# Eight-core attention and gated FFN: the last two slots put in another order

**Trace summary.** The page is one execution under the profiler, slowest core; times in us unless marked ns, Lnnn a source line. Parts: engine busy times, 40 slices in busy tenths (PEclk is TensorE's granted clock), DMA queues, the critical chain, the costliest instruction groups (busy, mean ns, idle before and its releaser), DMA issues.

```text
span 882.8 us, 17129 instructions; the slowest of 8 cores (878.7 to 882.8 us)
## 1 busy us (share of the span) xinstructions
PE 817.8 (93%) x5162; PEld 431.0 (49%) x5162; DVE 497.6 (56%) x1092; ACT 604.7 (68%) x1281; POOL 206.1 (23%) x172
## 2 busy tenths in 40 slices
PE   0598996999999999999999999999999999998986
PEld 0353543464554546464554546464555546443554
DVE  4426355556566657556556657656556656353544
ACT  0266883777777777777777777777777777788410
POOL 1000023131304123131304113131304113131350
PEclk9889997999999999999999999999999999999998
DMA  9922720031221212030221313021121202020202
GB/s 179 219 42 78 138 97 12 3 113 43 77 80 49 108 49 109 1 132 26 78 79 49 109 49 108 1 104 53 68 89 49 108 1 109 1 86 12 96 1 96
DMA packets 12887, 63.99 MB, mean 72 GB/s; under 512 B 2048, under 2 KB 3584, under 8 KB 6144
## 3 DMA queue, kind: packets, MB, share of 16 engines
q1 hardware_dynamic: 10752, 55.69, 18.1%
q0 software_dynamic: 2048, 7.21, 5.0%
HBM read 49.39 MB, written 16.78 MB: 75 GB/s over the span
## 4 chain that ended last, share of the span: by engine, by line
PE 83%; issue 6%; ACT 5%; DMA 3%; DVE 2%; POOL 1%; ACTq 0%; POOLq 0%; DVEq 0%; SPq 0%
PE ps_x L491 14%; PE ps_o L531 13%; PE ps_m L508 12%; PE ps_m L628 12%; PE ps_o L533 11%; PE ps_m L598 6%; PE ps_m L580 6%; ACT s_E L1279 4%; PE ps_m L561 2%; DMA s_x<-xn 2%; PE ps_m L544 2%; PE ps_m L633 1%; DMA s_xg<-xn 1%; DVE s_h1g L960 1%; PE ps_m L647 0%
## 5 line engine op out<-in xcount | busy, mean ns | idle before, releaser
L1279 ACT ACTIVATE s_E<-ps_x 128x1024 bf16<-128x1024 f32 x512 | 520.3, 1021 | 193.9 <-PE ps_x L493 193.0
L531 PE MATMUL ps_o<-s_E,s_vs 128*128 128x512 bf16 x512 | 195.7, 382 | 1.3 <-DVE s_vs L877 1.2
L533 PE MATMUL ps_o<-s_E,s_vs 128*128 128x512 bf16 x512 | 194.5, 380 | 0.0
L508 PE MATMUL ps_m<-s_wv,s_h1T 128*128 128x512 bf16 x512 | 123.5, 382 | 1.5 <-DVE s_vr L859 1.5
L440 POOL TENSOR_TENSOR s_xsq<-s_x 128x1024 f32<-128x1024 f32 x16 | 30.3, 1895 | 402.4 <-DVE s_x L1010 402.4
L628 PE MATMUL ps_m<-s_h,s_wwt 128*128 128x256 bf16 x960 | 123.2, 275 | 0.0
L491 PE MATMUL ps_x<-s_qn,s_ks 64*128 64x512 bf16 x256 | 97.1, 379 | 8.8 <-ACT s_E L1279 8.8
L628 PEld LDWEIGHTS ps_m<-s_h,s_wwt 128*128 128x128 bf16 x960 | 91.2, 99 | 26.7 <-issue 13.2
L491 PE MATMUL ps_x<-s_qn,s_kn 64*128 64x512 bf16 x256 | 99.7, 390 | 3.0 <-ACT s_E L1279 2.2
L1279 ACT ACTIVATION_READ_ACCUMULATOR s_E<-ps_x 128x1 f32 x512 | 102.2, 200 | 0.0
L493 PE MATMUL ps_x<-s_qn,s_ks 64*128 64x512 bf16 x256 | 99.8, 390 | 0.0
(11 more groups left out here) (128 smaller groups left out, 995.4 us busy)
## 6 DMA issues: line engine op xcount, KB each, us to landing
s_x<-xt SPq DMA_DIRECT2D x16, 1024.0 KB, 5.5
s_xg<-xn SPq DMA_DIRECT2D x15, 1024.0 KB, 4.9
y<-s_x SPq DMA_DIRECT2D x15, 1024.0 KB, 4.4
s_ks<-s_kn SPq DMA_DIRECT2D x30, 128.0 KB, 3.5
s_wv<-wv POOLq DMA_DIRECT2D x1, 2048.0 KB, 35.7
s_wwt<-wwt POOLq DMA_DIRECT2D x1, 2048.0 KB, 19.6
s_wk<-wk POOLq DMA_DIRECT2D x1, 1024.0 KB, 15.2
s_wq<-wq POOLq DMA_DIRECT2D x1, 1024.0 KB, 22.7
```

The source lines that it names most:

```text
L508: mm = e.matmul(out[:], h1T[b % 2][:, d, tt * 128:(tt + 1) * 128], wv[:, d * 1024 + s * 512:d * 1024 + (s + 1) * 512], start=(d == 0), sto ...
L531: e.matmul(ps_o[:, 0:512], w, et[:, 0:512], start=(i % 16 == 0), stop=(i % 16 == 15))
L533: e.matmul(ps_o[:, 512:1024], w, et[:, 512:1024], start=(i % 16 == 0), stop=(i % 16 == 15)).then_inc(p_o, 1)
L1279: e.activation(etile(g), ps_x[g % 2][:], AF.Exp, bias=0.0, scale=SCALE, accum_out=spart[b % 2][:, i:i + 1]).then_inc(a_e, 1)
```

**Starting point.**

- median of 3 runs: 885.24 us
- profiled execution, its own time: 884.39 us
- its span, first to last instruction (core 6): 882.8 us
- spans of the eight cores: 878.7 to 882.8 us
- mean granted TensorE clock by core: 0.976 to 0.982
- TensorE matmul busy: 817.8 us, 93%
- ScalarE busy: 604.7 us, 68%
- VectorE busy: 497.6 us, 56%
- GpSimd busy: 206.1 us, 23%
- chain that ended last: TensorE, issue, ScalarE: 83%, 6%, 5%

**Task.**

```python
# x: [16, 2048, 1024]; reshape (not a transpose) splits heads: one head sees 256 tokens' rows
def attn(x):
    q = (x @ Mq).reshape(B, 8, C, 64); k = (x @ Mk).reshape(B, 8, C, 64)
    v = (x @ Mv).reshape(B, 8, C, 128)
    s = einsum('bhik,bhjk->bhij', q, k) / sqrt(64)
    return einsum('bhij,bhjv->bhiv', softmax(s, axis=2), v).reshape(B, C, -1)  # over i
def ffn(x):
    proj = l2norm(x @ Wp.T + bp)                   # 256 wide
    lw = softmax(proj @ l2norm(sim) * exp(min(temp, CLAMP)))   # 4 experts
    gate = lw where it is the largest, else 0
    return x @ W.T + sum_e gate[e] * (x @ Wd[e].T) @ Wu[e].T   # ranks 1, 2, 4, 8
x = x + attn(layernorm(x))
x = x + ffn(layernorm(x))
```

**Patch.** In slot 15 TensorE takes four output steps a gap in pairs 1 to 4 and 6 to 9, projects block 13 between them, runs ffn of block 13 in pairs 10 to 13, and the statistics of block 14 behind scores(14). VectorE and ScalarE finish the second norm of block 14 within that slot. Slot 16 begins with the projections of block 14; gates and ffn(0) stand between the two halves of the output of block 15. For block 15 GpSimd keeps the sums of x and the first half's squares; ScalarE squares the second half, VectorE adds those up, and the norm is applied in two halves of 128 tokens, each with a semaphore that one projection waits for.

```diff
@@ -428,7 +432,7 @@
             wait_transposed(e, 2)
             e.dma_start(wwt[:], dr["wwt"].ap()).then_inc(W["wwt"], 16)
             e.dma_start(wup[:], dr["wup"].ap()).then_inc(W["wup"], 16)
-            for b in range(NBLK):
+            for b in range(NBLK - 1):
                 xx = x2[b % 2]
                 n = 10 * b
 
@@ -469,6 +473,29 @@
                                 ).then_inc(g_ln, 1)
 
 
+            b = NBLK - 1
+            xx = x2[b % 2]
+            n = 10 * b
+            e.wait_ge(d_xo, 4 * b + 2)
+            e.wait_ge(g_ln, n)
+            e.tensor_tensor(xsq[:], xx[:, 0:1024], xx[:, 0:1024], op=ALU.mult
+                            ).then_inc(g_ln, 1)
+            e.tensor_tensor(pa[:], xx[:, 0:512], xx[:, 512:1024], op=ALU.add
+                            ).then_inc(g_ln, 1)
+            e.wait_ge(g_ln, n + 2)
+            e.tensor_tensor(pb[:], xsq[:, 0:512], xsq[:, 512:1024], op=ALU.add
+                            ).then_inc(g_ln, 1)
+            e.wait_ge(d_xo, 4 * b + 4)
+            e.wait_ge(g_ln, n + 3)
+            e.tensor_tensor(pa[:], pa[:], xx[:, 1024:1536], op=ALU.add).then_inc(g_ln, 1)
+            e.wait_ge(g_ln, n + 4)
+            e.tensor_tensor(pa[:], pa[:], xx[:, 1536:2048], op=ALU.add).then_inc(g_ln, 1)
+            e.wait_ge(g_ln, n + 5)
+            e.wait_ge(a_r2, b)
+            e.tensor_tensor(pc[:, 0:256], pa[:, 0:256], pa[:, 256:512], op=ALU.add
+                            ).then_inc(g_ln, 1)
+
+
         def tensor_prog(e):
             def scores(b, pair):
 
@@ -540,7 +567,11 @@
                     return
                 free_bank(e, t, "ST")
                 out = bank(t, "ST")
-                e.wait_ge(g_ln, 10 * (b + 1))
+                if b == NBLK - 1:
+                    e.wait_ge(g_ln, 10 * b + 6)
+                    e.wait_ge(d_s2, 3)
+                else:
+                    e.wait_ge(g_ln, 10 * (b + 1))
                 e.matmul(out[:], ones32[:], pc[:], start=True, stop=True
                          ).then_inc(p_st, 1)
 
@@ -548,7 +579,9 @@
                 b = t - 2
                 if not is_block(b):
                     return
-                if tt == 0:
+                if b == NBLK - 1:
+                    e.wait_ge(d_hl, tt + 1)
+                elif tt == 0:
                     e.wait_ge(d_h2, b + 1)
                     if b == 0:
                         e.wait_ge(W["rows2"], 16)
@@ -798,18 +831,38 @@
             scores(t, 15)
             output(t, 28, 4)
 
-            for t in range(2, NBLK):
+            for t in range(2, NBLK - 1):
                 slot(t)
 
 
-            t = NBLK
+
+            t = NBLK - 1
+            scores(t, 0)
             statistics(t)
-            output(t, 0, 16)
+            for pair in range(1, 5):
+                scores(t, pair)
+                output(t, 4 * pair - 4, 4)
+            scores(t, 5)
             project(t, 0)
             project(t, 1)
-            output(t, 16, 16)
+            for pair in range(6, 10):
+                scores(t, pair)
+                output(t, 4 * pair - 8, 4)
+            gates(t)
+            for pair in range(10, 14):
+                scores(t, pair)
+                ffn(t, pair - 10)
+            scores(t, 14)
+            statistics(t + 1)
+            scores(t, 15)
+
+            t = NBLK
+            project(t, 0)
+            project(t, 1)
+            output(t, 0, 16)
             gates(t)
             ffn(t, 0)
+            output(t, 16, 16)
             ffn(t, 1)
             ffn(t, 2)
             statistics(t + 1)
@@ -917,6 +970,34 @@
 
             def tokens(b):
                 return xg1 if b == 1 else xg
+
+            def sum_last():
+
+                b = NBLK - 1
+                e.wait_ge(a_sx, 1)
+                e.wait_ge(g_ln, 10 * b + 3)
+                e.tensor_tensor(pb[:], pb[:], xsq[:, 0:512], op=ALU.add).then_inc(d_s2, 1)
+                e.wait_ge(d_s2, 1)
+                e.tensor_tensor(pb[:], pb[:], xsq[:, 512:1024], op=ALU.add).then_inc(d_s2, 1)
+                e.wait_ge(d_s2, 2)
+                e.wait_ge(a_r2, b)
+                e.tensor_tensor(pc[:, 256:512], pb[:, 0:256], pb[:, 256:512], op=ALU.add
+                                ).then_inc(d_s2, 1)
+
+            def norm_last(half):
+
+                b = NBLK - 1
+                c = slice(half * 128, (half + 1) * 128)
+                h3 = h2.rearrange("p (a b) -> p a b", b=256)[:, :, c]
+                if half == 0:
+                    e.wait_ge(p_f, 4 * b)
+                e.tensor_tensor(h3, x2[b % 2].rearrange("p (a b) -> p a b", b=256)[:, :, c],
+                                m2[:, c].unsqueeze(1).broadcast_to([128, DT, 128]),
+                                op=ALU.subtract).then_inc(d_hx, 1)
+                e.wait_ge(d_hx, half + 1)
+                e.wait_ge(a_r2, b + 1)
+                e.tensor_tensor(h3, h3, rs2[:, c].unsqueeze(1).broadcast_to([128, DT, 128]),
+                                op=ALU.mult).then_inc(d_hl, 1)
 
             def first_stats(b):
 
@@ -1244,15 +1325,37 @@
             logits(t, 1)
             winner(t)
             gate_down(t)
+            gates(t)
             add_attention(t, 1)
-            gates(t)
             add_ffn(t, 0)
             add_ffn(t, 1)
             add_ffn(t, 2)
+            add_ffn(t, 3)
             variance(t + 1)
             second_norm(t + 1)
             second_scale(t + 1)
+
+            t = NBLK
+            sums(t)
+            scale_values(t, 0)
+            scale_values(t, 1)
+            scale_values(t, 2)
+            scale_values(t, 3)
+            logits(t, 0)
+            logits(t, 1)
+            winner(t)
+            gate_down(t)
+            gates(t)
+            add_attention(t, 0)
+            add_ffn(t, 0)
+            add_attention(t, 1)
+            add_ffn(t, 1)
+            sum_last()
+            add_ffn(t, 2)
+            variance(t + 1)
+            norm_last(0)
             add_ffn(t, 3)
+            norm_last(1)
             logits(t + 1, 0)
             logits(t + 1, 1)
             winner(t + 1)
@@ -1302,6 +1405,13 @@
                 e.activation(psq[:], bank(t, f"P{tt}")[:, 0:256], AF.Square,
                              accum_out=nsq[:, tt:tt + 1]).then_inc(done(t, f"P{tt}"), 1)
 
+            def square_last():
+
+                b = NBLK - 1
+                e.wait_ge(d_xo, 4 * (b + 1))
+                e.wait_ge(g_ln, 10 * b + 3)
+                e.activation(xsq[:], x2[b % 2][:, 1024:2048], AF.Square).then_inc(a_sx, 1)
+
             def norms(t):
                 b = t - 2
                 if not is_block(b):
@@ -1396,12 +1506,31 @@
                 gates(t)
                 exps(t, 20, 12)
 
-            for t in range(NBLK, NBLK + 2):
-                second_norm(t)
-                squares(t, 0)
-                squares(t, 1)
-                norms(t)
-                gates(t)
+            t = NBLK - 1
+            exps(t, 0, 4)
+            second_norm(t)
+            exps(t, 4, 9)
+            squares(t, 0)
+            exps(t, 13, 1)
+            squares(t, 1)
+            norms(t)
+            exps(t, 14, 2)
+            gates(t)
+            exps(t, 16, 14)
+            second_norm(t + 1)
+            exps(t, 30, 2)
+
+            t = NBLK
+            squares(t, 0)
+            squares(t, 1)
+            norms(t)
+            gates(t)
+            square_last()
+            second_norm(t + 1)
+            squares(t + 1, 0)
+            squares(t + 1, 1)
+            norms(t + 1)
+            gates(t + 1)
 
         with nc.Block() as blk:
             blk.tensor(tensor_prog)
```

More of the change, by code:

```diff
@@ L264, in build_program @@
         d_h2 = sem("d_h2")
+        d_s2 = sem("d_s2")
+        d_hx = sem("d_hx")
+        d_hl = sem("d_hl")
         d_bs = sem("d_bs")
@@ L280, in build_program @@
         a_l2 = sem("a_l2")
+        a_sx = sem("a_sx")
         a_r2 = sem("a_r2")
```

**Effect.** The edit hardly moved the run time (-0.39%).

The changed kernel takes 881.50 us (median of 6 runs) against 885.04 for the kernel before, measured again beside it: a ratio of 0.9961, 95% interval 0.9947 to 0.9974. It is faster, by 3.5 us; 7.7 were forecast. The time lies in the stated range of 872 to 883. One of the six runs of the kernel before, 1002.65 us, was a slow one; it stands in the median but not in the ratio.

The account below looks back on a forecast made before the run. TensorE sets the pace in the last two slots, held by ScalarE's exponentials and a serial chain behind the last output step. Ending 7.3 us earlier plus about 0.4 from the clock gives 885.2 - 7.7 = 877.5 us, range 872 to 883.

Parts of the forecast that it names:

- Slot 15 becomes bound by TensorE: Slot 15: four steps a gap give TensorE about 2.6 us against about 2.05 us of exponentials; scores(14) near 824.7.
- The boundary: Between slots 15 and 16: block 14's statistics and norm, about 8.2 us, some 3.5 idle; output of block 15 starts near 833.
- The forecast's strongest way to a slower kernel: Slots 15/16 boundary: block 14's norm idles TensorE, clock halves, output steps take far longer; ends near 888 us; no separate chance.
- Gates and ffn(0) ahead of the last output: Slot 16: 2.2 us between two sixteen-step halves of output; last output step ends near 849, 1.9 later than before.
- The sums: Behind the last output step: GpSimd three operations instead of eight, ScalarE squares, VectorE adds; statistics near 5.2 us.
- A clock that stays up in the tail: Behind the last output step: project(1) done at 14.0 us against 23.2 before; clock staying up gives about 0.4 more.

**Why the prediction was right in its direction and wrong in its size.**

The main cause of the measured gain is the new tail, not the rebuilt slots. With only the new tail (the sums of block 15 by three engines and its norm in halves) and slots 15 and 16 otherwise as before, the kernel took 881.5 us, as the whole change does; with only the rebuilt slots it took 889.3, against 885.1 for the kernel before. The rebuilt slots gain and lose: four output steps a gap are worth 2.2 us on top of the new tail (879.3 us), and the norm of block 14, put between the two slots, with its projections, gates and ffn(0) ahead of the last output step, takes the same 2.2 back (881.5); the clock behind the norm's wait is worth some 2.0 of that, as filling the wait shows below. The main cause of the shortfall is the clock: with TensorE's waits filled by matmuls whose results are not read, the changed kernel took 878.05 us, near the forecast of 877.5. Stretches of time below are read on the slowest core or are medians of the eight cores; where both are known, they agree within 0.2 us.

**Slot 15 becomes bound by TensorE: right.** Its busy time in the first 14.2 us rose from 10.77 to 13.28 us.

**The boundary: right in its wait, wrong in its price.** The forecast had 8.2 us from the last but one pair of scores, with the statistics of block 14 (the matmul with ones) behind it, to the output of block 15, 3.5 of them idle, and put all matmuls at full clock. It took 10.7 us, from 823.3 to 834.0. The wait for the norm was 3.89 us, but the granted clock averaged 0.69 over 823.3 to 834.2 us, and the two projections behind the wait took 4.2 us instead of 2.2. Output started only 1 us late all the same, at 834.0 for 833 forecast, because slot 15 was done with that pair of scores at 823.3, where the forecast had it near 824.7: two errors that partly cancel. Its last step ended at 850.1, for 849. With the wait filled, the clock stayed at 1.00 and output started 2.0 us sooner, counted from the start of slot 15. The forecast's strongest way to a slower kernel had the clock halving exactly here and holding through the output steps; it halved, but for the projections alone: the 16 output steps behind them ran at 1.00.

**Gates and ffn(0) ahead of the last output: booked only as a delay.** In the kernel before they ran beneath GpSimd's sums, where TensorE's time was free. With the old tail their move bought nothing: the last statistics came 10.0 us behind the last output step with it and without it. With the new tail they come 6.3 us behind it instead of 8.2, which is 1.9 us for the 2.2 us of work put ahead of that step: the move gives back no more than it costs. No run moved them alone. Without the move VectorE's sums stand behind its add of ffn(1); whether another order there would bring the 1.9 us for nothing was not tried.

**The sums: 1.1 us too short.** The forecast had statistics 5.2 us behind the last output step; they came 6.3 behind it. VectorE and GpSimd each add pairs of tiles in SBUF, at the same time. Timeline of the changed kernel, then of the kernel with the new tail and four output steps a gap but the norm of block 14 back in slot 16 (879.3 us), in which GpSimd is done before VectorE begins (start us, us, instruction):

```profile
851.86 1.27 POOL L490 TENSOR_TENSOR s_pa<-s_pa,s_x 128x512 f32<-128x512 f32 x1 [4.19 <-DVE s_x L1091]
853.27 1.57 POOL L492 TENSOR_TENSOR s_pa<-s_pa,s_x 128x512 f32<-128x512 f32 x1
853.83 1.57 DVE L981 TENSOR_TENSOR s_pb<-s_pb,s_xsq 128x512 f32<-128x512 f32 x1
855.57 0.69 DVE L984 TENSOR_TENSOR s_pc<-s_pb 128x256 f32<-128x256 f32 x1 [0.17 <-DVE s_pb L981]
```
```profile
847.69 1.27 POOL L490 TENSOR_TENSOR s_pa<-s_pa,s_x 128x512 f32<-128x512 f32 x1 [4.61 <-DVE s_x L1091]
849.11 1.27 POOL L492 TENSOR_TENSOR s_pa<-s_pa,s_x 128x512 f32<-128x512 f32 x1
850.58 0.72 POOL L495 TENSOR_TENSOR s_pc<-s_pa 128x256 f32<-128x256 f32 x1 [0.20 <-POOL s_pa L492]
852.69 0.69 DVE L981 TENSOR_TENSOR s_pb<-s_pb,s_xsq 128x512 f32<-128x512 f32 x1
853.55 0.43 DVE L984 TENSOR_TENSOR s_pc<-s_pb 128x256 f32<-128x256 f32 x1 [0.17 <-DVE s_pb L981]
```

VectorE's two adds took 0.88 and 0.26 us longer beside GpSimd's, together the 1.1. The statistics wait for both engines, though: apart, GpSimd's three adds took 3.6 us (847.69 to 851.30), so in the changed kernel they would have ended near 855.5, and VectorE's last ended at 856.3. By these rows, as an estimate, some 0.8 of the 1.1 is what the engines cost each other, and 0.3 is GpSimd's own chain. The Trainium skill, SBUF — State Buffer, section "Who interferes with whom", says that a VectorE instruction with two inputs in SBUF contends with a GpSimd instruction that reads SBUF. The Trainium skill, SBUF — State Buffer, section "Summary: rules for kernel authors", says that of two such instructions the one issued later is blocked until the other ends. The trace agrees: VectorE's long add began at 853.83 and was over 0.56 us behind the end of GpSimd's at 854.84, where it takes 0.69 alone.

**A clock that stays up in the tail: wrong.** The forecast had the last projection done 14.0 us behind the last output step and 0.4 us given back later by a clock that stays up. It was 16.6 us, and nothing was given back: 12.5 us from the last projection to the end, before and after. On two of the eight cores, 3 and 6, the clock did stay up there, and that stretch took 11.9 and 11.8. TensorE was busy 1.19 of 3.4, 0.08 of 2.5 and 1.19 of 2.5 us in its three waits, and ran the projection behind them at 0.54. With the waits filled that projection took 1.3 us instead of 2.2, and the 32 matmuls behind it 3.5 instead of 4.2.

The miss adds up: 1.1 us at the last output step, 2.6 from there to the last projection (1.1 of them in the sums, 1.1 in the last projection at half clock, the rest small steps of the norm), 0.4 behind it, 4.1 together, for a kernel that took 4.0 more than forecast. The step that failed is the same twice: a wait was foreseen, and the work behind it was priced at full clock, where it ran near half. At the boundary that cost 2.0 us, at the last projection 1.1. Filling the waits took 3.45 us of the 4.0 away (878.05 us). That the clock, and not some other effect of the added matmuls, brought this is shown in the same two stretches, where nothing but the granted clock and TensorE's durations changed: from the last statistics to the first projection behind them it took 5.5 us with the fill and without it.

The Trainium skill, TensorE: Matmul & The Clock Gate, section "What's actually happening", puts it so: "the default state is throttled, and activity releases the throttle." The filled waits agree with it: granted clock 1.00 where it had been 0.69 and 0.54.

**What to carry to other kernels.**

When a serial step is put between two stretches of TensorE work, price the wait twice: its length, and the matmuls behind it at half clock; here 3.9 us of wait cost a further 2.0. Before work is moved ahead of a wait, ask what it was hidden beneath: gates and ffn(0) were free behind the last output step until the sums became short, and even then moving them gave back 1.9 us of the 2.2 that they take. Test the parts of a change apart: here one part brought all of the gain, a second some 2 us more, and a third took those back. The new tail and the four-step gaps with the waits filled, but without the norm in slot 15, were not run together.

**What the runs showed of the hardware that was not expected.**

- 37 matmuls without use, some 8 us of TensorE time, made the kernel 3.45 us faster, because the granted clock stayed at 1.00 (2.4 GHz) instead of falling to 0.5 (1.2 GHz) behind the two waits.
- The clock can also fall once work has begun again. In the kernel with the new tail and four output steps a gap but the norm of block 14 back in slot 16, TensorE waited 1.20, 0.61 and 2.24 us with scores and statistics between, began the output at full clock (0.22 us from matmul to matmul), and about 1.3 us later went on at 0.43 us from matmul to matmul for eight of them, at a granted clock of 0.50 from 829.5 to 832.9, then at 0.22 again:

```profile
829.29 0.42 PE L560 MATMUL ps_o<-s_E,s_vs 128*128 128x512 bf16 x1
829.51 0.63 PE L558 MATMUL ps_o<-s_E,s_vs 128*128 128x512 bf16 x1
829.92 0.63 PE L560 MATMUL ps_o<-s_E,s_vs 128*128 128x512 bf16 x1
...
832.49 0.60 PE L560 MATMUL ps_o<-s_E,s_vs 128*128 128x512 bf16 x1
832.91 0.39 PE L558 MATMUL ps_o<-s_E,s_vs 128*128 128x512 bf16 x1
```

- Two adds of the same size, one on VectorE and one on GpSimd, took 1.57 us each side by side, and 0.69 and 1.27 apart.
